# Another order for the first sample of a cross-attention and two-layer transformer kernel

**Trace summary.** One profiled execution on the slowest core, in us unless ns is written; L12 is line 12 of the kernel. 1 busy time (PEld: TensorE's weight loads), 2 busy tenths in 40 slices (PEclk: granted clock), 3 DMA queues, 4 the chain that ended last, 5 costly groups with the idle time before them and its releaser, 6 DMA issues.

```text
span 799.7 us, 19590 instructions
## 1 busy us (share of the span) xinstructions
PE 754.5 (94%) x7024; PEld 657.5 (82%) x7024; DVE 608.6 (76%) x1735; ACT 582.7 (73%) x1405; POOL 535.2 (67%) x700
## 2 busy tenths in 40 slices
PE   4999999997688999999999999998999999999977
PEld 4877777775566989898988989897988989898867
DVE  4788888873878787878878786788888787778632
ACT  4366777776377788787878888796977788787842
POOL 4126555554785785858668886869787786968534
PEclk9899999999899999999999999999999999999998
DMA  4044333220000001010001302031101101010111
GB/s 142 15 90 121 93 107 112 76 68 28 27 1 27 21 8 41 14 29 14 28 15 28 119 2 67 14 98 49 42 1 54 34 22 54 2 54 14 28 40 39
DMA packets 46511, 36.79 MB, mean 46 GB/s; under 512 B 11420, under 2 KB 43856, under 8 KB 46416
## 3 DMA queue, kind: packets, MB, share of 16 engines
q1 hardware_dynamic: 43696, 31.80, 13.8%
q10 hardware_dynamic: 2720, 3.76, 1.4%
HBM read 22.96 MB, written 8.39 MB: 39 GB/s over the span
## 4 chain that ended last, share of the span: by engine, by line
PE 77%; DVE 9%; ACT 5%; POOL 4%; issue 2%; DMA 1%; SPq 1%; POOLq 0%; DVEq 0%; ACTq 0%
PE ps L1220 15%; PE ps L1144 13%; PE ps L600 6%; PE ps L1231 6%; PE ps L1203 6%; PE ps L1191 5%; PE ps L1169 5%; DVE x_nm L917 4%; PE ps L1178 4%; PE ps L1156 4%; PE ps L645 3%; PE ps L685 3%; PE ps L669 3%; PE ps L1123 1%; ACT l_probs L1291 1%
## 5 line engine op out<-in xcount | busy, mean ns | idle before, releaser
L1350 POOL TENSOR_TENSOR l_probs<-l_probs,l_share 128x128 f32<-128x128 f32 (+1 forms) x256 | 123.8, 510 | 67.8 <-DVE l_share L1445 67.8
L1291 ACT ACTIVATE l_probs<-l_probs,l_nm 128x128 f32<-128x128 f32 (+1 forms) x256 | 113.3, 444 | 19.2 <-DVE l_nm L1440 19.1
L1369 POOL TENSOR_TENSOR l_ulo<-l_uf,l_uhi 128x256 fp32r<-128x256 f32 x96 | 72.5, 756 | 54.3 <-ACT l_uhi L1319 54.3
L1335 POOL TENSOR_TENSOR l_rnorm<-l_ssq,r_mhalf 128x8 f32<-128x8 f32 x64 | 104.7, 1644 | 2.9 <-DVE l_ssq L1416 1.4
L1440 DVE CUSTOM_DVE_ANT_0 l_probs<-ps,r_mask,l_rnorm 128x128 f32<-128x128 f32 (+1 forms) x256 | 92.8, 409 | 5.0 <-PE ps L1169 3.9
L1488 DVE SCALAR_TENSOR_TENSOR l_uf<-ps,r_b,l_gate 128x256 f32<-128x256 f32 x96 | 46.2, 482 | 56.6 <-ACT l_gate L1312 38.8
L917 DVE TENSOR_REDUCE x_nm<-ps 128x2 f32<-128x512 f32 x128 | 79.9, 683 | 10.8 <-PE ps L645 9.3
L1220 PE MATMUL ps<-l_zThi,r_w1hi 128*128 128x256 f32 x352 | 76.2, 299 | 4.2 <-POOL r_w1lo L210 2.8
L1220 PE MATMUL ps<-l_zTlo,r_w1hi 128*128 128x256 f32 x352 | 71.3, 284 | 0.0
L1220 PE MATMUL ps<-l_zThi,r_w1lo 128*128 128x256 f32 x352 | 71.3, 284 | 0.0
L762 ACT ACTIVATE x_probs<-ps 128x512 f32<-128x512 f32 x128 | 66.0, 606 | 6.7 <-PE ps L672 5.7
(11 more groups left out here) (165 smaller groups left out, 2383.2 us busy)
## 6 DMA issues: line engine op xcount, KB each, us to landing
r_yn<-y SPq DMA_DIRECT2D x16, 256.0 KB, 2.8
r_w_landing<-in_w SPq DMA_DIRECT2D x4, 640.0 KB, 5.1
x_xin<-in_x SPq DMA_DIRECT2D x8, 256.0 KB, 2.8
x_cin<-in_ctx SPq DMA_DIRECT2D x8, 256.0 KB, 3.2
x_xres<-in_x SPq DMA_DIRECT2D x8, 256.0 KB, 3.9
x<-x_x SPq DMA_DIRECT2D x8, 256.0 KB, 5.2
y<-x_y SPq DMA_DIRECT2D x8, 256.0 KB, 2.2
l_h<-l_y SPq DMA_DIRECT2D x16, 128.0 KB, 2.8
```

Source lines behind the costliest of these rows:

```text
L1291: last = act.activation(probs[:, g, at], probs[:, g, at], ACT.Exp, scale=-1.0, bias=nm[:, b, g, t:t + 1], accum_out=total[:, b, g, t:t + 1])
L1335: pool.tensor_tensor(rnorm[:, b, t, c], ssq[:, b, t, c], mhalf[:, :], ALU.pow).then_inc(norm_ready.sem, 1)
L1350: last = pool.tensor_tensor(p, p, share[:, b, g, t:t + 1].to_broadcast([P, (t + 1) * P]), ALU.mult)
L1369: pool.tensor_tensor(u[1][0:r, g], uf[0:r, g % 2], u[0][0:r, g].bitcast(F32), ALU.subtract).then_inc(u_lo.sem, 1)
```

**Starting point.**

| | before |
|---|---|
| median of 3 runs | 802.21 us (799.98 to 802.88) |
| profiled execution: its own time | 801.52 us |
| profiled execution: span of the trace | 799.7 us |
| TensorE (PE) busy | 94%, 7024 matmuls |
| VectorE (DVE) busy | 76% |
| ScalarE (ACT) busy | 73% |
| GpSimd (POOL) busy | 67% |
| TensorE's share of the chain that ended last | 77% |
| granted TensorE clock, mean | 0.984 |

**Task.**

```python
x = x + xattn(_layernorm(x), ctx, wq, bq, wk, bk, wv, bv)      # 8 samples, 256 x 256, 16 heads of 16
x = x + ffn(_layernorm(x), ...)                                # two layers: local attention, gated MLP

def xattn(q, k, v, ...):
    qh, kh, vh = split_heads(q @ wq + bq), split_heads(k @ wk + bk), split_heads(v @ wv + bv)
    probs = softmax(einsum('bhqd,bhkd->bhqk', qh, kh) * scale)
    return einsum('bhqk,bhkd->bhqd', probs, vh)
```

**Patch.** Sample 0 gets lists of its own for the four engines; the later samples keep theirs. TensorE multiplies zeros (16 products of 128 x 512 at the start, and two after each of the maxima 1 to 4). The first x is normed by VectorE in one pass a tile in place of two by GpSimd. The weights of keys and queries are split by halves of eight heads, between other work; the loads of the query and value weights are issued after ScalarE's first activation. Both halves of keys and queries stand ahead of all maxima, and the next sample's first keys ahead of the turn of the maxima.

```diff
+START = {
+    "PE": [("warm", 0, 16), ("turn_x", 0, 0), ("keys", 0, 0), ("queries", 0, 0), ("keys", 0, 1), ("queries", 0, 1), ("max", 0, 0),
+        ("max", 0, 1), ("warm", 0, 2), ("max", 0, 2), ("warm", 0, 2), ("max", 0, 3), ("warm", 0, 2), ("max", 0, 4),
+        ("warm", 0, 2), ("max", 0, 5), ("values", 0, 0), ("max", 0, 6), ("turn_x", 1, 0), ("max", 0, 7), ("keys", 1, 0)],
+    "ACT": [("split_weights", 0, 0), ("high_ctx", 0, 0), ("split_weights", 1, 0), ("split_weights", 0, 1),
+        ("split_weights", 1, 1), ("high_x", 0, 0), ("split_weights", 2, 0), ("high_k", 0, 0), ("high_q", 0, 0),
+        ("high_k", 0, 1), ("high_q", 0, 1), ("high_ctx", 1, 0), ("picks", 0, 0), ("high_x", 1, 0)],
+    "DVE": [("stats_in", 0, 0), ("split_weights", 0, 0), ("norm_first", 0, 0), ("low_ctx", 0, 0), ("split_weights", 1, 0),
+        ("low_x", 0, 0), ("split_weights", 0, 1), ("low_bias", 0, 0), ("split_weights", 1, 1), ("low_k", 0, 0),
+        ("stats_in", 1, 0), ("low_q", 0, 0), ("take", 0, 0), ("low_k", 0, 1), ("take", 0, 1), ("low_q", 0, 1),
+        ("take", 0, 2), ("split_weights", 2, 0), ("take", 0, 3), ("take", 0, 4), ("take", 0, 5), ("take", 0, 6),
+        ("take", 0, 7), ("bias_v", 0, 0), ("low_x", 1, 0)],
+    "POOL": [("norm_in", 0, 0), ("norm_in", 1, 0), ("low_ctx", 1, 0)],
 }
 
 
@@ -295,17 +311,14 @@
 }
 
 
-SEAM = {'PE': (193, 1, 5, 1), 'ACT': (100, 1), 'DVE': (150, 1, 2, 2), 'POOL': (44, 1, 2, 1)}
+SEAM = {"PE": (198, 1, 5, 1), "ACT": (106, 1), "DVE": (157, 1, 2, 2), "POOL": (44, 1, 2, 1)}
 
 
 def samples(engine):
 
     listed = [(stage, k + ahead, g) for k in range(-3, B + 2) for stage, ahead, g in CROSS[engine] if 0 <= k + ahead < B]
...
-    if engine == "PE":
-        listed.remove(("keys", 0, 0))
-        listed.insert(listed.index(("turn_x", 0, 0)), ("keys", 0, 0))
-    if engine == "DVE":
-        listed.insert(listed.index(("low_x", 0, 0)), ("low_ctx", 0, 0))
+    first = START[engine]
+    listed = first + [item for item in listed if item not in first]
...
+    def normed(s):
+
+        return (norm_first, 1) if s == 0 else norm_ready[0].of(s, 0)
+
+    def in_heads(c, g, d):
+
+        split = wraw[:, c, d].rearrange("p (h r) -> p h r", r=XD)[:, 8 * g:8 * g + 8]
+        return split.unsqueeze(2).to_broadcast([P, 8, 2, XD])
...
-        pe.wait_ge(ident_in, 16)
+        pe.wait_ge(at_work, 1)
...
+            if stage == "warm":
+                for _ in range(g):
+                    pe.matmul(banks.psum[7][:, :], mrow[:, 0, 0:P], mrow[:, :, :].rearrange("p b t -> p (b t)"), start=True, stop=True)
             if stage == "turn_x":
-                pe.wait_ge(*norm_ready[0].of(s, 0))
+                if s == 0:
+                    pe.wait_ge(ident_in, 16)
+                pe.wait_ge(*normed(s))
                 turn_in(s, "turn_x", xn)
             if stage == "keys":
-                if s == 0 and g == 0:
-                    pe.wait_ge(whi_ready, 1)
-                    pe.wait_ge(wlo_ready, 1)
+                if s == 0:
+                    pe.wait_ge(*whi_ready.of(0, g))
+                    pe.wait_ge(*wlo_ready.of(0, g))
                 if g == 0:
                     pe.wait_ge(*ctx_split(s))
                 project(s, g, "keys", 0)
             if stage == "queries":
-                if s == 0 and g == 0:
-                    pe.wait_ge(whi_ready, 2)
-                    pe.wait_ge(wlo_ready, 2)
+                if s == 0:
+                    pe.wait_ge(*whi_ready.of(1, g))
+                    pe.wait_ge(*wlo_ready.of(1, g))
                 if g == 0:
                     pe.wait_ge(*lo_x.of(s, 0))
                 project(s, g, "queries", 1)
             if stage == "values":
                 if s == 0:
...
         load_weights(0)
-        load_weights(1)
         act.wait_ge(set_up, 1)
         act.activation(unread[:, :], mhalf[:, 0:1], ACT.Exp)
+        load_weights(1)
         load_weights(2)
-        high_weights(0)
 
         def step(stage, s, g):
             b = s % 2
+            if stage == "split_weights":
+                if g == 0:
+                    act.wait_ge(weights_in[s], 16)
+                if s < 2:
+                    for d in range(KD):
+                        done = act.activation(wslot[0][:, s, d, 8 * g:8 * g + 8], in_heads(s, g, d), ACT.Copy)
+                else:
+                    done = act.activation(wv[0][:, :, :], wraw[:, 2], ACT.Copy)
+                done.then_inc(whi_ready.sem, 1)
+            if stage == "picks":
+                act.wait_ge(columns_in, 16)
+                act.activation(sel[:, :, :], picks.unsqueeze(2).to_broadcast([P, XH, P]), ACT.Copy).then_inc(sel_cast, 1)
...
-                if s == 0 and i == 0:
-                    high_weights(1)
-                    act.wait_ge(weights_in[2], 16)
-                    act.activation(wv[0][:, :, :], wraw[:, 2], ACT.Copy).then_inc(whi_ready, 1)
-                    act.wait_ge(columns_in, 16)
-                    act.activation(sel[:, :, :], picks.unsqueeze(2).to_broadcast([P, XH, P]), ACT.Copy).then_inc(sel_cast, 1)
...
+        pool.memset(mrow[:, :, :], 0.0).then_inc(at_work, 1)
...
-                normalise(s, 0, xin, xn)
+                if s >= 1:
+                    normalise(s, 0, xin, xn)
...
-                low_weights(0)
                 dve.wait_ge(*hi_ctx.of(s, 0))
                 dve.tensor_tensor(lo[:, b, 0], cin[:, b], hi[:, b, 0].bitcast(F32), ALU.subtract).then_inc(lo_ctx_first, 1)
+            if stage == "split_weights":
+                dve.wait_ge(*whi_ready.of(s, g))
+                if s < 2:
+                    for d in range(KD):
+                        done = dve.tensor_tensor(wslot[1][:, s, d, 8 * g:8 * g + 8], in_heads(s, g, d),
+                                                 wslot[0][:, s, d, 8 * g:8 * g + 8].bitcast(F32), ALU.subtract)
+                else:
+                    done = dve.tensor_tensor(wv[1][:, :, :], wraw[:, 2], wv[0][:, :, :].bitcast(F32), ALU.subtract)
+                done.then_inc(wlo_ready.sem, 1)
+            if stage == "norm_first":
+                dve.wait_ge(*rstd_ready[0].of(s, 0))
+                for t in range(T):
+                    done = dve.tensor_scalar(xn[:, b, t], xin[:, b, t], mv[:, b, 0, t, 0:1], rstd[:, b, 0, t:t + 1],
+                                             ALU.subtract, ALU.mult)
+                done.then_inc(norm_first, 1)
+            if stage == "low_bias":
                 dve.wait_ge(columns_in, 16)
                 dve.tensor_tensor(low_bias[:, :], bias[:, 1], low[:, 0:1].to_broadcast([P, GROUPS]),
                                   ALU.mult).then_inc(low_ready, 1)
-                low_weights(1)
-                dve.wait_ge(whi_ready, 3)
-                dve.tensor_tensor(wv[1][:, :, :], wraw[:, 2], wv[0][:, :, :].bitcast(F32),
-                                  ALU.subtract).then_inc(wlo_ready, 1)
```

More of the change, by code:

```diff
@@ L257 @@
 }
+START = {
[11 more added lines that the diff above has]
+    "POOL": [("norm_in", 0, 0), ("norm_in", 1, 0), ("low_ctx", 1, 0)],
+}
 LAYER = {
@@ L459, in cross_attention @@
     rden = sb("rden", [P, 2, T, XH], F32)
-    sel_cast, padded = sem("sel_cast"), sem("padded")
+    sel_cast, padded, at_work = sem("sel_cast"), sem("padded"), sem("at_work")
     weights_in = [sem(f"weights_in{c}") for c in range(3)]
     columns_in, bv_in = sem("columns_in"), sem("bv_in")
-    whi_ready, wlo_ready, set_up, low_ready = sem("whi_ready"), sem("wlo_ready"), sem("set_up"), sem("low_ready")
+    set_up, low_ready, norm_first = sem("set_up"), sem("low_ready"), sem("norm_first")
+    whi_ready, wlo_ready = [count(name, did(engine, "split_weights")) for name, engine in (("whi_ready", "ACT"), ("wlo_ready", "DVE"))]
     everyone = list(range(B))
@@ L472, in cross_attention @@
                               for name in ("stats_ready", "var_ready")]
-    eps_added, rstd_ready, centred, norm_ready = [[count(f"{name}{i}", did("POOL", stage))
-                                                   for i, stage in enumerate(("norm_in", "norm_out"))]
-                                                  for name in ("eps_added", "rstd_ready", "centred", "norm_ready")]
+    eps_added, rstd_ready = [[count(f"{name}{i}", did("POOL", stage)) for i, stage in enumerate(("norm_in", "norm_out"))]
+                             for name in ("eps_added", "rstd_ready")]
+    centred, norm_ready = [[count(f"{name}{i}", did("POOL", stage)[1 - i:]) for i, stage in enumerate(("norm_in", "norm_out"))]
+                           for name in ("centred", "norm_ready")]
     hi_ctx, hi_x = count("hi_ctx", did("ACT", "high_ctx")), count("hi_x", did("ACT", "high_x"))
@@ L531, in load_x @@
             if s < B:
-                wait_for(sp, norm_ready[0].of(s - 2, 0))
+                if s >= 2:
+                    sp.wait_ge(*normed(s - 2))
                 sp.dma_start(xin[:, s % 2], io["x"][s].rearrange("(t p) d -> p t d", p=P)).then_inc(x_in[s % 2].sem, 16)
@@ L624, in step @@
                 if s == 0:
```

(17 more changed lines are left out.)

**Estimate beforehand.** The first 35 us were taken as bound by a chain through all engines, ending in VectorE's maxima; 4.6 us from an earlier last maximum plus 1.1 from the next keys gave 5.7, so 802.2 to 796.5 us, range 794.0 to 800.5.

**Outcome.** About level: a run takes 0.47% more time than it did.

The changed kernel takes 806.35 us (median of 20 runs, 801.95 to 808.86) against 802.63 us for the kernel before (20 runs, 799.98 to 805.94). The ratio is 1.0047, with a 95% interval of 1.0034 to 1.0061: the kernel is 3.7 us slower, where 5.7 us less were forecast.

A forecast was written before the change was run, and what follows sets the result against it.

The forecast's parts named there:

- The last maximum: VectorE's last take of the first sample's maxima: forecast at about 27.3 us, 4.6 us earlier than 31.87.
- Normed x: First x after its norm, moved to VectorE from the root's end at 7.24 us: ready at about 7.9, not 9.7.
- The zeros from the start: TensorE's zero products from about 1 us raise the clock, so the 48 projections take about 6 us, from about 8.7.
- The first maxima: First sample's first maxima, after the projections and the waits for the splits: forecast near 15 us.
- The low clock at 27 us: Granted clock of 0.51 under the late maxima: to go with the zeros between, already counted in the 5.7 us.
- What is gained before the first scores: TensorE is busy nearly all the time from 35.17 us, so the 5.7 us gained earlier should reach the end whole.
- Moving the next sample's keys ahead: These keys, 1.77 us after the maxima, go before them: about 1.1 us saved of the 3.3 from 31.87 to 35.17.
- The price of a pair of maxima at the low clock: In the slower case, each pair of maxima costs TensorE about 1.2 us and its zeros 0.9.
- 5.47 / 24: Time per 256-column matmul at half clock, from 24 early projection matmuls in 5.47 us; basis for the slower case's costs.
- 16 times 0.60: VectorE's time for the first sample's sixteen maxima at 0.60 us each, put at 9.7 us.
- a first score at 35.17 us: Start of the first scores in the profile of the kernel before, from which TensorE is busy nearly all the time.
- The rival given: Zeros don't lift the clock, TensorE outlasts VectorE, first scores at 36 us: 803 us; no separate chance, slower overall 0.07.

**Why the prediction was wrong.**

The prediction was 796.5 us in 794.0 to 800.5, with a chance of 0.66 for a faster kernel. The measured time is 806.35 us.

**The main cause of the outcome.** The new order puts all projections of the first sample ahead of its first maxima. From 16 to 20 us TensorE then has little to do, the maxima of two more heads and four products of zeros, and waits for VectorE, which must take the first maxima and make the second low halves of keys and queries before two PSUM banks are free for the next maxima (waits of 1.28 and 0.80 us). TensorE is busy for 2.35 of these 4 us; then its granted clock falls to 0.50, for 10 to 20 us in three traces, where the kernel before had 3.4 to 6.8 us in three. At 1.2 GHz TensorE is slower than VectorE: the maxima of two heads and their zeros take it 2.1 us, and VectorE 1.3. The last maximum, forecast for 27.3 us, was taken at 33.0, and the first scores came at 34.5 to 36.2 us. With the second half of the queries put back between the first maxima, and VectorE's low half of the keys ahead of them, TensorE was busy for all of these 4 us, the clock held to 30 us, and the kernel took 799.9 us against 801.25 for the kernel before on the same chip, ratio 0.9982 (0.9967 to 0.9996), against 1.0047 for the change as it is. Which of the two moves did more wasn't tried.

**What was right.** Normed x was put at about 7.9 us, and was there at 7.83. The zeros from the start were to raise the clock before the projections: it rose at 7.3 us, and 36 matmuls took 4.55 us where 24 had taken 5.47 before. The first maxima were put near 15 us and came at 15.5. A start near the forecast one can be had: with the queries put back between the maxima, the last maximum was at 26.8 us (forecast 27.3) and the first scores at 29.2 (29.5 by the forecast's sum). That the numbers meet so well is in part luck, since that is another order, in which VectorE took its first maximum 0.8 us earlier. In the forecast's own order, with the clock held by more zeros in the waits, the last maximum came at 29.4 us and the first scores at 31.7.

**The step that failed.** "The low clock at 27 us should go with the zeros between" was taken for granted in the sum. The clock fell at 21 us instead and stayed low for 13.7. The zeros stand two at a time, 0.54 us at full clock, and in the longest waits, behind the first maxima, that was too little: TensorE was busy for 2.35 of 4 us with them. The second half of the queries, which the change moves ahead of the maxima, had stood between them before. The forecast counted what an earlier start saves and not that these 12 matmuls kept TensorE at work while VectorE was the limit, nor that the maxima would wait for the banks that the projections fill. The zeros then turned against it: two of them take 0.97 us at the low clock, and the kernel without the eight between took 804.0 us against 806.7. More of them hold the clock, but aren't free: with fourteen more between the maxima the kernel took 802.2 us, and with the waits filled up to the first scores the clock never fell in the start, zeros stood on the chain with 7.8 us, and the time was 801.1 us, ratio 0.9992.

**A second step that failed.** What is gained before the first scores was to reach the end whole. In the traces it doesn't. The kernel with the queries put back led the trace that the forecast was read from by 4.7 us at 175 us, and by 0.5 at 235: it had 6.8 us at half clock from 180.3 us and 3.4 from 221.2, which that trace doesn't have.

**Terms mis-sized.** Moving the next sample's keys ahead was to save 1.1 us of the 3.3 between the last maximum and the first scores. In the trace it takes 2.9 us, so 0.4 are saved: at the low clock those keys take 2.86 us and end 1.5 us after the last maximum, and the turn of the maxima stands behind them. The price of a pair of maxima at the low clock, 1.2 us, came true (1.15), but 5.47 / 24 gives 1.8 for their eight matmuls; and 16 times 0.60 is 9.6, not 9.7.

**The base was mis-sized too.** The forecast subtracted from a first score at 35.17 us. That trace of before had the clock rise at 20.4 us. In two more traces of the same start it rose at 12.2 and 12.7 us, and the first scores came at 32.2. So even the start that came out near the forecast gains 3 us on these two, not 5.7, and its time is lower by 1.4 us, not by 5.7.

**The other side.** The rival given was that the zeros don't lift the clock, TensorE outlasts VectorE and the scores start at 36 us, for 803 us. The end of it came true, with scores at 35.9 and 36.2 us, by another way: the clock was lifted, and lost again. The 803 us were too low even so, and the 0.27 and 0.07 for a kernel within 0.5% or slower left too little for it.

**What stays open.** The cut kernels, cross-attention alone, differ by 2.3 us, the full ones by 3.7 to 4.5. The rest lies behind 180 us, where stretches of 3.4 to 10 us at half clock come and go between executions. Between 180 us and the end the changed kernel's two traces moved by -0.3 and +6.6 us against the first trace of before, and the second trace of before by +1.1. The kernel with the queries between gave back 4.0 us there. One pattern is worth knowing. Of the seven full traces of the changed kernel and its variants, five have 6.8 us at half clock that begin between 180 and 188 us, and 3.4 more that begin between 221 and 229, and lose 3.9 to 4.5 us between 175 and 235 us; the two others lose 0 and 1.3, and the second trace of before 1.0. That is as much as the whole measured loss. But the two traces of before are among its best by the clock: their mean is 0.984 and 0.985, the median of 29 further executions 0.980. By an estimate from that difference (0.004 of 800 us, halved speed) an ordinary execution of before has some 6 us more at half clock as well. So the traces can't tell whether the new start makes these stretches likelier or whether chance did. What the runs support is that the start makes about half of the loss or more.

By the Trainium skill ("TensorE: Matmul & The Clock Gate", section "HAM oscillation — how this bites in real kernels") waits of TensorE between short bursts of matmuls bring its clock down again. The page's waits are for DMA and last 3 to 5 us each. This case's traces agree in kind and not in size: 2.35 and 2.14 of 4 us busy came ahead of the two falls near 21 us, and the longest single wait there in the first of them was 1.28 us, for VectorE.

**What to carry to other kernels.**

Where another engine is the limit, full-width matmuls between its steps are not in the way: here they kept TensorE's clock up, and moving them ahead cost more than they took (about 5 us, for 12 matmuls of 1.64 us and one change of VectorE's order). Work moved ahead also fills banks that the next stage then waits for. Before an order is changed, look at what each engine is left with in the stretch where the limit lies elsewhere, and at the granted clock behind it. Useful work that can be moved into a wait is worth more than products of zeros, which cost their time as soon as TensorE is the limit. And a sum of a few microseconds should not be subtracted from one trace: the same kernel's start ended at 32.2 or at 35.2 us.

**What the runs showed of the hardware.**

- The same kernel's TensorE clock first rose at 20.4 us in one execution and at 12.2 us in another, with the same work up to there. That alone moved the first scores by 3 us. The Trainium skill ("TensorE: Matmul & The Clock Gate", section "What's actually happening") says that the monitor behind the clock runs free of the kernel's start, so that the point of change varies by half a microsecond. These two traces show it vary by 8.2 us, far more than that.
- All complete stretches at half clock in the eleven traces lasted 3.4, 6.8, 10.2, 13.7 or 20.5 us.
- Products of zeros count as work for the clock: in the changed kernel it rose at 7.3 and 6.6 us when TensorE had done nothing but multiply zeros, from 1.3 us on. With zeros in all waits up to the first scores, at 32.9 us, it stayed at 1.00 from 6.4 to 183.9 us in one execution. Eight of them, two at a time between the maxima, did not prevent the fall at 21 us.
- Once the clock had fallen in the changed kernel, TensorE was busy for most of the time and it still took 13.7 and 20.5 us to come back, with maxima of 32 rows, zeros, transposes and a few projections in turns. Without the eight zeros between it took 6.8 us. Which kind of work counts how much wasn't measured.
